# Clipping and laying of quantised weights, scales and centring moved between engines in an attention and feed-forward kernel

## The edit

- GpSimd clips the rounded weights in place, as float32; ScalarE lays them as bf16, in halves. VectorE's clip is gone.
- VectorE sums |w3| in place of ScalarE.
- The scales of x and of the output move from VectorE to GpSimd; small factors of x on VectorE now lie in PSUM.
- Tiles 0-1 and 4-7 of x are centred on ScalarE (before: on VectorE, on GpSimd). VectorE evacuates the first transposes.
- Dummies: 10 before the first transposes become 2; (8, 4, 4) behind the first three up-projections become (14, 8, 10).

```diff
@@ -165,7 +165,8 @@
         hn = sb("hn", [P, NG, DH])
         hw = sb("hw", [P, NG, DH])
         x1 = sb("x1", [P, TILES, E])
-        ts = sb("ts", [P, 12, TILES])
+        ts = sb("ts", [P, 13, TILES])
+        absx, clipx, invx = (sm[:, k, 0:TILES] for k in (1, 2, 7))
         xq = sb("xq", [P, TILES, E], F16)
         xqT = sb("xqT", [P, TILES, JE * P], BF16)
...
@@ -355,14 +356,14 @@
                                            ALU.mult, ALU.add)
                 last.then_inc(s["wround_ready"], 1)
-            def lay_weights(n):
-
-                wf, wq = ((w1f, w1q), (w2f, w2q), (w3f, w3q))[n]
-                wq = wq[:, :, :].rearrange("p a b -> p (a b)")
+            def clip_weights(n):
+
+                wf = (w1f, w2f, w3f)[n]
                 pool.wait_ge(s["wround_ready"], n + 1)
                 for c in range(0, JE * FF, PIECE):
-                    last = g.tensor_scalar(wq[:, c:c + PIECE], wf[:, c:c + PIECE], 1.0, -ROUND32, ALU.mult, ALU.add)
-                last.then_inc(s["wq_laid"], 1)
+                    last = g.tensor_scalar(wf[:, c:c + PIECE], wf[:, c:c + PIECE], ROUND32 + 1.0, ROUND32 - 1.0,
+                                           ALU.min, ALU.max)
+                last.then_inc(s["wclip_ready"], 1)
             def scale_heads(bh):
@@ -394,11 +395,17 @@
                 g.tensor_tensor(ts[:, 2, ht], ts[:, 1, ht], nhalf[:, 0:ht.stop - ht.start], ALU.pow
                                 ).then_inc(s["ra_ready"], 1)
-            def centre_last_x():
-                pool.wait_ge(s["z_ready"], 3)
-                for t in range(HALF, TILES):
-                    last = g.tensor_scalar(q[:, t, :], x1[:, t, :], 1.0, ts[:, 11, t:t + 1], ALU.mult, ALU.add)
-                last.then_inc(s["centred1"], 1)
+            def scales_of_x(n):
+
+                ht = tile_groups[n]
+                pool.wait_ge(s["qx_ready"], n + 1)
+                pool.wait_ge(s["wmean_ready"], 2)
+                g.tensor_scalar(ts[:, 8, ht], ts[:, 4, ht], wmean[:, 1:2], 1.0 / QMAX, ALU.mult, ALU.mult)
+                link(g.tensor_scalar(ts[:, 12, ht], ts[:, 4, ht], wmean[:, 1:2], 1.0 / (QMAX * FF), ALU.mult, ALU.mult))
+                g.tensor_scalar(ts[:, 7, ht], ts[:, 4, ht], wmean[:, 0:1], 1.0 / QMAX, ALU.mult, ALU.mult
+                                ).then_inc(s["sx_ready"], 1)
+                g.tensor_tensor(ts[:, 9, ht], ts[:, 8, ht], ts[:, 12, ht], ALU.mult).then_inc(s["c_ready"], 1)
+                pool.wait_ge(s["c_ready"], n + 1)
             def quantise_x(tiles):
@@ -408,14 +415,15 @@
                 last.then_inc(s["xq_pool"], 1)
             round_weights(0)
-            lay_weights(0)
+            clip_weights(0)
             round_weights(1)
-            lay_weights(1)
+            clip_weights(1)
             pool.wait_ge(s["ld_ln"], 32)
             scale_heads(0)
             residual(0)
             round_weights(2)
-            lay_weights(2)
+            clip_weights(2)
+            scales_of_x(0)
             scale_heads(1)
             inverse_root(1)
             residual(1)
@@ -437,6 +445,13 @@
                 g.tensor_scalar(hq[:, t % 2, :], hb[:, t % 4, :], fs[:, 6, t:t + 1], ROUND16, ALU.mult, ALU.add
                                 ).then_inc(s["hq_ready"], 1)
+            def scale_out(t):
+
+                pool.wait_ge(s["clip_ready"], t + 1)
+                pool.wait_ge(s["wmean_ready"], 3)
+                g.tensor_scalar(ts[:, 10, t:t + 1], fs[:, 5, t:t + 1], wmean[:, 2:3], 1.0 / QMAX, ALU.mult, ALU.mult
+                                ).then_inc(s["os_ready"], 1)
+
             def add_residual(t):
                 pool.wait_ge(s["o_scaled"], t + 1)
                 if t >= 2:
@@ -448,11 +463,18 @@
                     inverse_rms(i)
                 if 1 <= i < TILES - 1:
                     quantise_h(i - 1)
+                    scale_out(i - 1)
+                if i == TILES - 1:
+                    scale_out(i - 1)
+                if i == TILES:
+                    scale_out(i - 1)
+                if i == 0:
+                    scales_of_x(1)
                 if i == 1:
-                    centre_last_x()
                     inverse_root(2)
                 if i == 2:
                     quantise_x(range(HALF + 2, TILES))
+                    scales_of_x(2)
                 if LAG <= i < TILES + LAG - 2:
                     add_residual(i - LAG)
@@ -517,8 +539,7 @@
                 if i:
                     act.wait_ge(s["wabs_ready"], i)
                 w = wf.shape[1] // 2
-                waste = (sq if i < 4 else hn)[:, :, :].rearrange("p n d -> p (n d)")
-                a.activation(waste, wf[:, half * w:(half + 1) * w], ACT.Abs,
+                a.activation(sq[:, :, :].rearrange("p n d -> p (n d)"), wf[:, half * w:(half + 1) * w], ACT.Abs,
                              accum_out=wabs[:, i:i + 1]).then_inc(s["wabs_ready"], 1)
             def evacuate_heads(bh, b):
@@ -561,11 +582,19 @@
                 act.wait_ge(s["lz_ready"], 1)
                 a.activation(ts[:, 2, ht], ts[:, 0, ht], ACT.Exp, scale=-0.5).then_inc(s["ra_a"], 1)
-            def centre_x():
-                act.wait_ge(s["z_ready"], 2)
-                for t in range(2, HALF):
+            def centre_x(n):
+                act.wait_ge(s["z_ready"], n + 1)
+                for t in range(tile_groups[n].start, tile_groups[n].stop):
                     last = a.activation(q[:, t, :], x1[:, t, :], ACT.Identity, bias=ts[:, 11, t:t + 1])
-                last.then_inc(s["centred_b"], 1)
+                last.then_inc(s[("centred_a", "centred_b", "centred1")[n]], 1)
+
+            def lay_weights(n, half):
+
+                wf, wq = ((w1f, w1q), (w2f, w2q), (w3f, w3q))[n]
+                c = slice(half * FF, (half + 1) * FF)
+                act.wait_ge(s["wclip_ready"], n + 1)
+                a.activation(wq[:, :, :].rearrange("p a b -> p (a b)")[:, c], wf[:, c], ACT.Copy, bias=-ROUND32
+                             ).then_inc(s["wq_ready"], 1)
             def quantise_x(tiles):
                 act.wait_ge(s["qx_ready"], group_of(tiles[0]) + 1)
@@ -573,12 +602,10 @@
                     last = a.activation(xq[:, t, :], q[:, t, :], ACT.Copy, scale=ts[:, 6, t:t + 1], bias=ROUND16)
                 last.then_inc(s["xq_act"], 1)
-            def evacuate_xT(n):
-
-                ht = tile_groups[n]
-                act.wait_ge(s["xT_laid"], n + 1)
-                a.activation(xqT[:, ht, :].rearrange("p t c -> p (t c)"), bank16[(0, 4)[n]][:, 0:512], ACT.Copy,
-                             bias=-ROUND16).then_inc(s[("xqTa_ready", "xqTb_ready")[n]], 1)
+            def evacuate_xT():
+                act.wait_ge(s["xT_laid"], 2)
+                a.activation(xqT[:, 2:HALF, :].rearrange("p t c -> p (t c)"), bank16[4][:, 0:512], ACT.Copy,
+                             bias=-ROUND16).then_inc(s["xqTb_ready"], 1)
             def floor_of(bh):
                 act.wait_ge(s["nfmT_ready"], bh + 1)
@@ -627,11 +654,15 @@
                     evacuate_heads(0, 2)
                     square_heads(0, 1)
                     square_normaliser(0, 0)
-                    weight_sum(4)
+                    lay_weights(0, 0)
                 if k == 4:
                     square_normaliser(0, 1)
                     inverse_head_deviation(0)
-                    weight_sum(5)
+                    lay_weights(0, 1)
+                if k == 5:
+                    lay_weights(1, 0)
+                    lay_weights(1, 1)
+            centre_x(0)
             inverse_root_of_first()
             evacuate_heads(1, 0)
             evacuate_heads(1, 1)
@@ -640,17 +671,16 @@
             evacuate_heads(1, 2)
             square_heads(1, 1)
             square_normaliser(1, 0)
-            evacuate_xT(0)
             square_normaliser(1, 1)
             inverse_head_deviation(1)
             act.wait_ge(s["eab_ready"], 2)
             act.wait_ge(s["l1p_ready"], 2)
             a.activation(eab[:, 0, 0:1], eab[:, 1, 0:1], ACT.Silu).then_inc(s["act_chain"], 1)
-            centre_x()
+            centre_x(1)
             for i in range(TILES + LAG):
                 if i < TILES:
-                    act.wait_ge(s["c_ready"], group_of(i) + 1)
+                    act.wait_ge(s["sx_ready"], group_of(i) + 1)
                     for f in range(2):
                         act.wait_ge(s["up_done"], 2 * i + f + 1)
                         a.activation(sil[:, f, :], bank[2 * f][:, :], ACT.Silu, scale=ts[:, 7, i:i + 1]
@@ -664,13 +694,18 @@
                     a.activation(hqT[:, t % 2, :], bank16[(4, 6)[t % 2]], ACT.Copy, bias=-ROUND16
                                  ).then_inc(s["hqT_even"], 1)
                 if i == 1:
-                    evacuate_xT(1)
+                    evacuate_xT()
+                if i == 2:
+                    centre_x(2)
                 if i < TILES:
                     act.wait_ge(s["h_ready"], 2 * i + 2)
                     if i:
```

(92 more changed lines are left out.)

## The program it belongs to

```python
def rmsnorm(x):
    return x * jax.lax.rsqrt(jnp.mean(x * x, axis=-1, keepdims=True) + 1e-06)
def activation_quant(x):
    scale = 127.0 / jnp.clip(jnp.max(jnp.abs(x), axis=-1, keepdims=True), EPS, None)
    return jnp.clip(jnp.round(x * scale), -128, 127) / scale
def weight_quant(w):
    scale = 1.0 / jnp.clip(jnp.mean(jnp.abs(w)), EPS, None)
    return jnp.clip(jnp.round(w * scale), -1, 1) / scale
# bitlinear(x, w) = activation_quant(rmsnorm(x)) @ weight_quant(w).T
h = jax.nn.silu(bitlinear(x, w1)) * bitlinear(x, w2)
return bitlinear(h, w3)
# attention, per head:
C = qk * jnp.exp(log_D - max_log_D)
normalizer = jnp.maximum(jnp.abs(C.sum(-1, keepdims=True)), jnp.exp(-max_log_D))
h = (C / (normalizer + EPS)) @ v        # then a norm over the head, times ln_scale
# whole: x = x + attention(layernorm(x), ctx); x = x + ffn(layernorm(x))
```

## Baseline

| what | value |
|---|---|
| median of 3 runs | 110.22 us (109.35 to 111.15) |
| profiled execution: time, span | 110.34 us, 108.3 us |
| PE, DVE busy | 87.3 us (81%), 82.0 us (76%) |
| POOL, ACT busy | 70.2 us (65%), 65.2 us (60%) |
| chain that ended last | PE 33%, DVE 30%, ACT 10%, DMA 10%, issue 6%, POOL 6% |
| granted TensorE clock, mean | 0.921 |

### Profiler output for the unedited kernel

How to read it: one execution, slowest core, us unless ns; L and a number is a source line. 1 busy time by engine, 2 the same in 40 slices (tenths; PEclk the granted TensorE clock), 3 DMA queues, 4 the chain that set the end, 5 groups by cost and what they waited for, 6 DMA issues and landing times.

```text
span 108.3 us, 3192 instructions
## 1 busy us (share of the span) xinstructions
PE 87.3 (81%) x1255; PEld 51.9 (48%) x1255; DVE 82.0 (76%) x219; ACT 65.2 (60%) x129; POOL 70.2 (65%) x115
## 2 busy tenths in 40 slices
PE   5998997999999998993797964747536999978860
PEld 2346746338668765862733321312032556646640
DVE  1077799993842869999992989999969398799750
ACT  0414596959869797247054974734086569799800
POOL 8910038989999999599950483089832537778820
PEclk9999999999999999997559999996695589999999
DMA  1999971489210000000000000000000000110214
GB/s 50 318 308 380 398 310 44 53 342 358 92 18 6 9 3 6 6 0 6 0 0 0 0 0 0 3 0 0 0 0 6 0 0 0 48 48 6 88 58 145
DMA packets 6642, 8.42 MB, mean 78 GB/s; under 512 B 1484, under 2 KB 5324, under 8 KB 6628
## 3 DMA queue, kind: packets, MB, share of 16 engines
q1 hardware_dynamic: 6016, 7.80, 21.1%
q10 hardware_dynamic: 612, 0.42, 1.5%
HBM read 6.97 MB, written 1.25 MB: 76 GB/s over the span
## 4 chain that ended last, share of the span: by engine, by line
PE 33%; DVE 30%; ACT 10%; DMA 10%; issue 6%; POOL 6%; SPq 1%; POOLq 1%; DVEq 0%; ACTq 0%
DMA xs<-x 7%; PE bank L1145 7%; PE bank L1029 6%; PE bank L1085 5%; PE bank L1253 5%; DVE kbd L982 5%; DVE fs L995 3%; PE bank L1106 3%; PE bank L1095 3%; DVE C L909 2%; DMA out<-C 2%; POOL hq L437 2%; POOL C L444 2%; DVE st L836 2%; DVE ts L859 2%
## 5 line engine op out<-in xcount | busy, mean ns | idle before, releaser
L1029 PE MATMUL bank<-warm 128*128 128x512 bf16 x71 | 20.5, 441 | 1.2 <-DVE warm L703 1.2
L1253 PE MATMUL bank<-w1q,xqT 128*128 128x512 bf16 x32 | 11.2, 436 | 5.9 <-DVE kbd L982 3.3
L909 DVE TENSOR_TENSOR C<-bank,D 128x512 f32<-128x512 f32 x16 | 10.3, 683 | 5.7 <-PE bank L1085 5.7
L982 DVE TENSOR_TENSOR kbd<-bank,D 128x512 f32<-128x512 f32 x16 | 10.5, 685 | 4.2 <-ACT D L656 4.2
L1029 PEld LDWEIGHTS bank<-warm 128*128 128x128 bf16 x71 | 7.5, 110 | 11.5 <-issue 5.3
L1145 PE MATMUL bank<-vbd,C 128*64 128x34 f32 x256 | 10.1, 235 | 3.1 <-DVE C L909 3.1
L593 ACT ACTIVATE D<-bank 128x512 f32<-128x512 f32 x16 | 9.3, 591 | 5.0 <-PE bank L1106 4.0
L656 ACT ACTIVATE D<-bank,ts 128x512 f32<-128x512 f32 x16 | 10.4, 681 | 2.5 <-PE bank L1253 2.3
L672 ACT ACTIVATE sq<-kbd 128x1024 f32<-128x1024 f32 x8 | 8.4, 1056 | 5.5 <-DVE kbd L982 5.3
L1253 PE MATMUL bank<-w2q,xqT 128*128 128x512 bf16 x32 | 11.4, 443 | 0.0
L1145 PEld LDWEIGHTS bank<-vbd,C 128*64 128x64 f32 x256 | 9.0, 148 | 4.8 <-DVE C L909 3.9
(11 more groups left out here) (135 smaller groups left out, 200.1 us busy)
## 6 DMA issues: line engine op xcount, KB each, us to landing
xs<-x SPq DMA_DIRECT2D x2, 512.0 KB, 6.3
kT<-ctxT SPq DMA_DIRECT2D x2, 512.0 KB, 7.8
vs<-vpair SPq DMA_DIRECT2D x2, 512.0 KB, 9.5
w1f<-w1T SPq DMA_DIRECT2D x1, 1024.0 KB, 12.1
w2f<-w2T SPq DMA_DIRECT2D x1, 1024.0 KB, 6.1
w3f<-w3T SPq DMA_DIRECT2D x1, 1024.0 KB, 8.6
out<-C SPq DMA_DIRECT2D x8, 128.0 KB, 1.8
gd<-gparts SPq DMA_DIRECT2D x2, 96.0 KB, 3.5
```

What stands on the lines that cost most here:

```text
L909: v.tensor_tensor(C[:, c % 2, :], bank[2 + c % 2][:, :], D[:, c % 3, :], ALU.mult).then_inc(s["C_ready"], 1)
L982: v.tensor_tensor(hb[:, i % 4, f * 512:(f + 1) * 512], bank[2 * f + 1][:, :], sil[:, f, :], ALU.mult).then_inc(s["h_ready"], 1)
L1029: mm(bank[b][:, :], warm[:, 0:P], warm[:, :], start=True, stop=True)
L1253: last = mm(bank[2 * f + n][:, :], xqT[:, i, j * P:(j + 1) * P], w[:, j, f * 512:(f + 1) * 512], start=(j == 0), stop=(j == JE - 1))
```

## Timing with the edit

New time over old: 0.956, so faster.

| kernel | median | ratio to before, 95% interval |
|---|---|---|
| before | 109.78 us (108.98 to 111.15, 4 runs) | |
| changed | 104.69 us (104.03 to 105.39, 4 runs) | 0.956 (0.944 to 0.968) |
| changed, measured again beside the last experiment | 103.57 us (102.09 to 105.66, 6 runs; before there 109.47) | 0.949 (0.939 to 0.960) |

The account below looks back on a forecast made before the run. A chain across engines bounds the kernel before the feed-forward part, VectorE within it. Gains of 3.3 us before and 1.2 us net within, less 0.3 us in GpSimd's tail, make 4.2 us: 106.0 us, range 103.4 to 108.8.

Parts of the forecast that it names:

- the terms ahead of the feed-forward part: Before the feed-forward part: last gated scores 1.1 us earlier, first transposes from 57.7 to 53.9 us, second-half norms 3.3 us earlier.
- The last gated scores come 1.1 us earlier: End of VectorE's score gating: w1's clip (1.16 us) goes, about half its gain lost; centring on ScalarE saves another half microsecond.
- The centring: Before the last gated scores: centring the first tiles on ScalarE, beside VectorE, takes half a microsecond off.
- GpSimd's lateness: Before VectorE's head norm: float32 clips take GpSimd 2.70 us instead of 2.37 us, so its head scaling comes 0.7 us later.
- The first transposes come at 53.9 us: Before the feed-forward part: factors without three scale operations and eight fewer dummies (3 us) bring them from 57.7 to 53.9 us.
- The feed-forward part gains 1.2 us net.: VectorE there loses 0.6 us of clip, 0.9 us of scales, 0.1 us a tile; ScalarE's layings eat half a microsecond.
- The half microsecond named for ScalarE's laying of w3: Feed-forward part: two ScalarE layings of w3, about 1 us each, before the second SiLU eat half a microsecond of the gain.
- VectorE's sum of |w3| costs nothing.: Before the feed-forward part: the last sum falls into VectorE's gaps at 29 to 34 us and costs nothing.
- GpSimd's scale of the output costs 0.3 us in its full tail.: Feed-forward part: GpSimd's extra output scale sits in its nearly full tail and loses 0.3 us.
- The way to the other side: First up-projections: with two dummies TensorE's clock may stay at half, giving 112.5 us; slower by over 2% had chance 0.06.

Follow-up runs that it names:

- the last experiment: Changed kernel with the weights clipped on VectorE and laid as bf16 by GpSimd again, ScalarE laying nothing: 106.40 us, ratio to before 0.980.
- a nearly equal kernel: Changed kernel with 8, 4 and 4 dummies behind the first three up-projections instead of 14, 8 and 10: 103.54 us, ratio to before 0.945.

## Review

### Why the prediction was right, and where it was mis-sized

The main cause of the measured gain: the line between the attention and the first up-projection became shorter. The first up-projection starts at 53.3 us instead of 58.65 us, and that 5.35 us is about the whole of the 5.1 to 5.9 us measured. Two things taken out of this line make up most of it. With the ten dummy matmuls cut to two in the old kernel, and nothing else, the time went from 109.77 to 106.78 us, 3.0 us, of which 1.8 us stand at the first up-projection. With the weights' clips alone put back on VectorE in the new kernel it went from 103.57 to 106.40 us, 2.8 us, of which 2.5 us stand there. Much of the rest of the line is the small factors of x: put back in SBUF they moved the first up-projection by 1.1 us, 0.4 us of which that execution had lost before. The three times (3.0, 2.8 and 1.4 us) add up to more than the gain; each was measured against another kernel, and each is uncertain by about a microsecond or more, so they rank the parts and do not divide the gain.

- The forecast was 106.0 us (103.4 to 108.8), 4.2 us less than the 110.22 us of before. Measured were 104.69 and 103.57 us. Direction, place and mechanism held; the terms ahead of the feed-forward part were too small.
- "The last gated scores come 1.1 us earlier": half a microsecond from VectorE's clip of w1, whose other half GpSimd's longer clips would eat, and half a microsecond from the centring. They came 1.9 us earlier, 1.6 us when the 0.3 us by which that execution already led at 38 us is taken off. The centring gave its half microsecond (from the gated scores before to the last ones 4.27 us instead of 4.84 us). The clip of w1 gave almost nothing: VectorE now waited 0.43 us for GpSimd's head scaling, and with the clips put back its head norm was 0.1 us later. What the sum lacked was the clip of w2, which stood right in front of the gated scores: from the start of the head norm to theirs it took 1.69 us instead of 2.65 us, and with the clips put back they came 1.04 us later, all but 0.1 us of it behind that clip. It was 1.0 us, and the forecast had it at nothing.
- GpSimd's lateness was priced at 0.7 us. It started its head scaling 0.5 us later but took 2.48 us for it instead of 2.94 us, and ended at 43.5 us as before (43.4 us). VectorE's clip of w1 had run beside it, and the two had slowed each other: that clip took 1.24 us, the equally large one of w3 0.68 us, and with the clips put back the scaling took 2.94 us again. The Trainium skill says in "SBUF — State Buffer", "Who interferes with whom", that VectorE in its two-port modes and GpSimd lock the same pair of ports, one blocking the other fully; the 0.46 us and their return agree.
- "The first transposes come at 53.9 us", 3.7 us behind the last gated scores. They came at 52.07 us, 2.6 us behind them. The quantised rows were ready after 2.5 us instead of 4.2 us, at 51.9 us, and TensorE was free just then, because the clock had not fallen yet: the last weighting took 1.26 us at full clock, not the 1.93 us of before, and the two dummies 0.61 us.
- The four small factor operations took 0.48, 0.89, 0.17 and 0.65 us before, each long one ending with a GpSimd instruction, and 0.16 us each after. The forecast had counted only the three scale operations that left VectorE; these four are what it missed behind the last gated scores. With the factors put back in SBUF one of them took 0.47 us at the first group and one 1.03 us later (it ended with a GpSimd instruction, at 74.4 us), so PSUM is part of it and the meeting with GpSimd the other part. The same section of the Trainium skill states that a VectorE instruction with at most one SBUF input, outside those modes, doesn't contend; the four with a PSUM operand took 0.16 us beside GpSimd's clip of w3, which agrees.
- "The feed-forward part gains 1.2 us net." From the first product to that of tile 4 it took 21.4 us instead of 22.25 us, 0.9 us less. To the last instruction it took 40.5 us instead of 42.6 us, but about 1 us of that came without any change in the feed-forward part: the old kernel with two dummies took 41.6 us. Against it the new kernel has 1.05 us less, near the 0.9 us (1.2 less 0.3) of the forecast. The half microsecond named for ScalarE's laying of w3 was right: with the laying taken away, the second product came 4.65 us behind the first instead of 5.13 us.
- "VectorE's sum of |w3| costs nothing." That held: the gated scores behind the two sums came at 30.52 and 34.57 us, 0.3 us earlier than before, as all else up to there.
- "GpSimd's scale of the output costs 0.3 us in its full tail." It cost nothing: its rounds were 3.52 us apart before and after; the 0.26 us filled the 0.33 us in which GpSimd had waited.
- The way to the other side was the clock, half through the first up-projection and the fourteen dummies (3.4 and 6.0 us), for a time of 112.5 us. That price, 6.5 us over the forecast, lets nearly all of the longer stretch reach the end, with no sum that shows it. The first half of it happened: the up-projection took 3.6 us and the dummies 3.98 us. But it was little of a loss, since VectorE was behind with its norms: with 8, 4 and 4 dummies in place of 14, 8 and 10 the second up-projection began 2.5 us earlier, VectorE's product 0.16 us earlier, and the time was 103.54 us against 103.57 us (and 104.69 us in its first measurement).

What stays open: how the rest divides between the centring on ScalarE, the scales on GpSimd and the factors in PSUM. No run took the first two apart. The third moved the time by 1.4 us against a nearly equal kernel measured beside it, by 0.3 or 1.4 us against the changed kernel's own medians.

### What to carry to other kernels

A dummy matmul in front of an instruction whose input may already be there is not free: compare the time at which the input is ready with the time at which TensorE gets to it, and price the dummies at the clock that is granted there, which may be half. Work moved off a busy engine can bring more than its own length, when it ran beside an engine that shares ports with it or when it opened a gap in front of TensorE. Sixteen dummies placed where nothing waits behind them moved the last instruction by less than 0.2 us, although the clock profile looked different.

### What the runs showed that was not expected

- A lower clock and a faster kernel went together: with two dummies in the old kernel the mean clock of the profiled execution was 0.901 instead of 0.921, and the time 3.0 us less.
- The same clips on VectorE cost more than they delayed: 1.0 us at the gated scores behind them, 2.5 us at the first product and 2.8 us in time. In the profiled execution with the clips put back, the granted clock was at half from 46 us on instead of from 52 us, and the groups of small matmuls took 1.93 and 1.99 us instead of 1.14 and 1.16 us. In the kernel before, with the same clips, it fell only at 50 us; why it fell so early is not shown, nor whether it did in the other executions.
- The last stores took 1.7 us longer in one execution of the changed kernel than in another whose instructions matched it within 0.1 us, a third of the effect that was being measured. There the last 18 packets of the output queue trickled in until about 101.5 us.
